# A fused two-attention transformer block on one core: max pass 28 slots ahead, own slots for three late preparations, and shift rows copied by GpSimd

### What does this kernel compute?

```python
x = x + attn_a(layernorm(x), qkv_w, qkv_b, out_w, out_b)      # softmax(q k / sqrt(16)) v, all 512 keys
x = x + ffn(layernorm(x), Wq, routers, leaf_values, Wout_w, Wout_b)
x = x + attn_b(layernorm(x), Wq, Wk, Wv, Wo)                   # rotary q and k, causal mask
x = x + ffn(layernorm(x), Wq, routers, leaf_values, Wout_w, Wout_b)

def ffn(x, ...):                    # 255 gates, 256 leaves
    gate = sigmoid((x @ Wq.T) @ routers.T)
    leaf_prob = product over the 8 levels of gate or 1 - gate
    return (leaf_prob @ leaf_values) @ Wout_w.T + Wout_b
```

### Which lines change?

LEAD goes from 24 to 28. For phases 1, 3 and 15 the preparations get slots of their own (LATE), and every step without an entry comes 9 slots later. The layer norm of phase 3 reads `x_plain` itself. The copies of the shift rows go from SyncE's program to GpSimd's, ahead of that slot's other GpSimd work.

```diff
--- before.py
+++ after.py
@@ -50,7 +50,7 @@
 STEPS = GROUPS * TILES
 SLOTS = STEPS * GROUP
 GROUP_SLOTS = SLOTS // GROUPS
-LEAD = 24
+LEAD = 28
 SHIFT_LAG = 2
 MIX_LAG = 8
 OUT_LAG = MIX_LAG + 1
@@ -104,6 +104,14 @@
     ("middle_q", 0, (), 21), ("middle_q", 1, (), 22), ("low_q", 0, (), 22), ("low_q", 1, (), 23),
 )
 
+LATE = {
+    ("moments", 0): ((), 0), ("moments", 1): ((), 1), ("spread", 0): ((), 1), ("normalize", 0): ((), 3),
+    ("normalize", 1): ((), 4), ("turn_normed", 0): ((6,), 7), ("turn_normed", 1): ((7,), 8),
+    ("heads_k", 0): ((9, 10), 10), ("heads_k", 1): ((11, 12), 12), ("heads_q", 0): ((15, 16), 16),
+    ("heads_q", 1): ((20, 20), 20), ("values", 0): ((26, 27), 28), ("values", 1): ((43, 45), 46),
+}
+LATE_BY = 9
+
 PREPARE_FIRST = (
     ("moments", 0), ("spread", 0), ("normalize", 0), ("moments", 1), ("spread", 1), ("normalize", 1),
     ("turn_normed", 0), ("turn_normed", 1), ("heads_k", 0), ("heads_k", 1), ("high_k", 0), ("heads_q", 0),
@@ -164,16 +172,25 @@
     return m in (1, AHEAD, PHASES - 1)
 
 
+def prepare_work(m):
+
+    for step, i, slots, slot in PREPARE_CAUSAL if causal(m) else PREPARE_PLAIN:
+        if not ready_late(m):
+            yield slots, slot, step, i
+        elif (step, i) in LATE:
+            yield *LATE[step, i], step, i
+        else:
+            yield slots, slot + LATE_BY, step, i
+
+
 def work_of(n):
 
     if n > 0:
         yield from ((slots, slot, step, i, n - 1) for step, i, slots, slot in FINISH)
     for m in range(max(n + 1, 1), min(n + 3, PHASES)):
-        for step, i, slots, slot in PREPARE_CAUSAL if causal(m) else PREPARE_PLAIN:
-            slots, slot = [(max(at, 0) if ready_late(m) else at) + SLOTS * (m - 1 - n) for at in slots], \
-                (max(slot, 0) if ready_late(m) else slot) + SLOTS * (m - 1 - n)
-            if 0 <= slot < SLOTS:
-                yield slots, slot, step, i, m
+        for slots, slot, step, i in prepare_work(m):
+            if 0 <= slot + SLOTS * (m - 1 - n) < SLOTS:
+                yield tuple(at % SLOTS for at in slots), slot % SLOTS, step, i, m
 
 
 def schedule(n):
@@ -411,7 +428,7 @@
 
             if n >= m:
                 return x_causal if causal(m) else x_plain
-            return x_in if not causal(m) else x_moved if m < PHASES - 1 else x_plain
+            return x_in if not causal(m) else x_plain if ready_late(m) else x_moved
 
         def kept(m):
 
@@ -439,23 +456,7 @@
                     sp.nop(nofuse=True)
                 sp.dma_start(x_again[:, :, :], one(x, element(m))).then_inc(on["x_again"], DMA)
 
-            def send_shift(n, slot):
-                n, unit, g, _, _ = score_unit(n, slot)
-                if not shift_due(n, unit):
-                    return
-                n, g = (n, g - 1) if g else (n - 1, GROUPS - 1)
-
-                sp.wait_ge(on["shift_row"], count.next("shift_row"))
-                sp.nop(nofuse=True)
-                sent = on["shift_sent0"] if g % 2 == 0 else on["shift_sent1"]
-                row = q_stack[n % 2][SHIFT_ROW:STACK_ROWS, GROUP * g:GROUP * (g + 1), :]
-                row = row.rearrange("o j (t b q) -> o (j t) b q", t=TILES, b=BLOCKS)
-                for b in range(BLOCKS):
-                    sp.dma_start(row[:, :, b, :], shift_rows[g % 2][COLS * b:COLS * b + GROUP * TILES, :])\
-                      .then_inc(sent, DMA)
-
             def core(n, slot):
-                send_shift(n, slot)
                 if slot == 0:
                     if n > 0:
 
@@ -563,8 +564,7 @@
                     count.add("stored")
 
             def opening():
-                for slot in range(-LEAD, 0):
-                    send_shift(0, slot)
+                pass
 
             def closing():
                 pass
@@ -612,7 +612,23 @@
             for s in range(2):
                 pool.dma_start(k_stack[s][SHIFT_ROW:STACK_ROWS, :, :], ones).then_inc(ones_set, DMA)
 
+            def send_shift(n, slot):
+                n, unit, g, _, _ = score_unit(n, slot)
+                if not shift_due(n, unit):
+                    return
+                n, g = (n, g - 1) if g else (n - 1, GROUPS - 1)
+
+                pool.wait_ge(on["shift_row"], count.next("shift_row"))
+                pool.nop(nofuse=True)
+                sent = on["shift_sent0"] if g % 2 == 0 else on["shift_sent1"]
+                row = q_stack[n % 2][SHIFT_ROW:STACK_ROWS, GROUP * g:GROUP * (g + 1), :]
+                row = row.rearrange("o j (t b q) -> o (j t) b q", t=TILES, b=BLOCKS)
+                for b in range(BLOCKS):
+                    pool.dma_start(row[:, :, b, :], shift_rows[g % 2][COLS * b:COLS * b + GROUP * TILES, :])\
+                      .then_inc(sent, DMA)
+
             def core(n, slot):
+                send_shift(n, slot)
                 step, r = slot // 4, slot % 4
                 if r == 3:
                     count.add("exp_done", GROUP)
@@ -690,6 +706,8 @@
 
             def opening():
                 pool.wait_ge(rest_loaded, DMA * len(REST))
+                for slot in range(-LEAD, 0):
+                    send_shift(0, slot)
 
             def closing():
                 pass
@@ -900,7 +918,7 @@
                 elif src is x_moved and i == 0:
 
                     dve.wait_ge(on["moved"], count.of("moved") * DMA)
-                elif n >= m or m == PHASES - 1:
+                elif n >= m or src is x_plain:
 
                     dve.wait_ge(on["x_ready"], count.of("x_ready"))
                 for t in (2 * i, 2 * i + 1):
```

### What did one profiled run look like?

The page is one execution under the profiler, slowest core; times in us unless marked ns, Lnnn a source line. Parts: engine busy times, 40 slices in busy tenths (PEclk is TensorE's granted clock), DMA queues, the critical chain, the costliest instruction groups (busy, mean ns, idle before and its releaser), DMA issues.

```text
span 1294.5 us, 18868 instructions
## 1 busy us (share of the span) xinstructions
PE 1128.0 (87%) x6160; PEld 559.3 (43%) x6160; DVE 925.2 (71%) x2599; ACT 722.7 (56%) x1457; POOL 304.7 (24%) x324
## 2 busy tenths in 40 slices
PE   5599997898997989969898899979899798898986
PEld 3133443454443454434543444435444344444444
DVE  3568685876986778857788668767698578766744
ACT  3066763666564754747556564656656465464551
POOL 3011102303241131502223022320324115252210
PEclk9599998999998999989999899989999898998988
DMA  7250400405013040322204140050401303021000
GB/s 206 51 115 17 98 17 17 131 1 131 2 54 110 18 99 1 92 73 55 61 1 138 27 114 1 6 158 1 114 2 43 105 18 98 1 62 38 18 1 33
DMA packets 67121, 75.33 MB, mean 58 GB/s; under 512 B 12464, under 2 KB 52816, under 8 KB 67024
## 3 DMA queue, kind: packets, MB, share of 16 engines
q1 hardware_dynamic: 66960, 74.09, 21.5%
q0 software_dynamic: 64, 0.03, 0.0%
HBM read 12.45 MB, written 4.19 MB: 13 GB/s over the span
## 4 chain that ended last, share of the span: by engine, by line
PE 51%; DVE 17%; SPq 8%; DMA 8%; issue 7%; ACT 4%; POOL 2%; DVEq 0%; POOLq 0%; ACTq 0%
PE ps_work L1180 13%; PE ps_out L1097 11%; PE ps_key L1073 10%; PE ps_max L1051 9%; DVE neg_max L812 6%; PE ps_work L1205 5%; DMA q_stack<-shift_rows 5%; SPq L454 3%; SPq L478 3%; DMA x_kept<-x_moved 3%; ACT probs L720 2%; PE ps_work L1151 2%; SPq L480 2%; DVE scratch L995 1%; DVE scratch L965 1%
## 5 line engine op out<-in xcount | busy, mean ns | idle before, releaser
L720 ACT ACTIVATE probs<-ps_key 128x512 f32<-128x512 f32 (+3 forms) x1024 | 514.4, 518 | 487.9 <-PE ps_key L1073 483.7
L812 DVE TENSOR_REDUCE neg_max<-ps_max 128x1 bf16<-128x512 f32 x512 | 338.9, 685 | 155.6 <-PE ps_max L1051 155.1
L1073 PE MATMUL ps_key<-q_stack,k_stack 97*128 97x512 bf16 (+3 forms) x1024 | 362.7, 357 | 89.3 <-DMA q_stack<-shift_rows 78.0
L1051 PE MATMUL ps_max<-k_stack,q_stack 96*128 96x512 bf16 (+3 forms) x1024 | 364.5, 359 | 31.1 <-DVE neg_max L812 13.6
L808 DVE CUSTOM_DVE_ANT_0 ps_max<-ps_max,mask_b 128x128 f32<-128x128 f32 (+3 forms) x512 | 248.5, 503 | 135.8 <-PE ps_max L1051 133.6
L1097 PE MATMUL ps_out<-probs,v_ones 128*32 128x512 f32 (+3 forms) x2048 | 241.2, 544 | 0.6 <-POOL probs L625 0.6
L1051 PEld LDWEIGHTS ps_max<-k_stack,q_stack 96*128 96x128 bf16 x1024 | 101.3, 99 | 297.0 <-DVE neg_max L812 111.4
L625 POOL TENSOR_SCALAR_AFFINE_SELECT probs<-probs 128x512 f32<-128x512 f32 x128 | 82.8, 647 | 506.1 <-ACT probs L720 505.5
L1073 PEld LDWEIGHTS ps_key<-q_stack,k_stack 97*128 97x128 bf16 x1024 | 102.3, 100 | 221.1 <-DMA q_stack<-shift_rows 87.7
L647 POOL TENSOR_TENSOR rstd<-variance,minus_half 128x4 f32<-128x4 f32 (+1 forms) x34 | 33.2, 975 | 297.4 <-DVE variance L920 266.6
L1151 PE MATMUL ps_work<-ident,scratch 128*128 128x128 f32 x384 | 67.2, 305 | 35.9 <-DVE scratch L937 22.9
(11 more groups left out here) (83 smaller groups left out, 1213.0 us busy)
## 6 DMA issues: line engine op xcount, KB each, us to landing
k_stack<-k_part SPq DMA_DIRECT2D x48, 256.0 KB
q_stack<-q_part SPq DMA_DIRECT2D x48, 256.0 KB
k_stack<-k_part SPq DMA_DIRECT2D x96, 128.0 KB
q_stack<-q_part SPq DMA_DIRECT2D x96, 128.0 KB
x_in<-in_x SPq DMA_DIRECT2D x8, 512.0 KB, 4.1
q_stack<-shift_rows SPq DMA_DIRECT2D x256, 1.0 KB, 1.7
x_again<-in_x SPq DMA_DIRECT2D x8, 512.0 KB, 4.0
x_moved<-x_plain SPq DMA_DIRECT2D x7, 512.0 KB, 3.4
```

Of the source, the lines that this page charges most:

```text
L720: act.activation(probs[step % RING][:, j, q0:T], ps_key[slot % 2][:, 0:T - q0], ACT.Exp, scale=SCALE).then_inc(on["exp_done"], 1)
L812: dve.tensor_reduce(out=dst, in_=src, axis=AX_X, op=ALU.max, negate=True)\
L1051: pe.matmul(dst[:, 0:keys], q_stack[n % 2][0:SPLIT_ROWS, h, P * qt:P * qt + P], k_stack[n % 2][0:SPLIT_ROWS, h, 0:keys], start=True, stop= ...
L1073: pe.matmul(ps_key[slot % 2][:, 0:T - q0], k_stack[n % 2][0:STACK_ROWS, h, P * kb:P * kb + P], q_stack[n % 2][0:STACK_ROWS, h, q0:T], star ...
```

### How fast was the old version?

| | before |
|---|---|
| time, median of 3 | 1295.37 us (1293.68 to 1297.98) |
| profiled execution: its time / span | 1296.21 / 1294.5 us |
| mean granted TensorE clock | 0.931 |
| TensorE matmul busy | 1128.0 us (87%) |
| VectorE busy | 925.2 us (71%) |
| ScalarE busy | 722.7 us (56%) |
| GpSimd busy | 304.7 us (24%) |
| one max of a plain tile (L812) | 685 ns |
| shift copies: issues, KB each, issue to landing | 256, 1.0 KB, 1.7 us (median) |
| chain that ended last: DMA `q_stack<-shift_rows` / SyncE queue L454 | 5% / 3% |

### What did the forecast say?

TensorE was taken to bound the kernel, busy 1128.0 of 1294.5 us. 78 us gained (65 and 13), 26 lost to uncovered waits, other costs partly within that share: about -50 us, so 1243 us, range 1215 to 1272.

### What happened to the run time?

The edit saved 4.2% of the run time.

The kernel after takes 1241.8 us (1237.74 to 1247.75), the one before 1296.67 us in the same comparison: a ratio of 0.958, 95% interval 0.952 to 0.964, or 4.2% faster.

What follows compares the result with a forecast made beforehand.

Steps and rivals of the forecast that it cites:

- 60 to 70 of the 78.0 us of waits: TensorE's by-key matmuls waiting for the copied shift row: 60 to 70 of 78 us were expected to go.
- Leaving SyncE's queue: Shift copies queued behind SyncE's stack copies, the last landing 4.38 us after issue instead of 1.7; the change takes them out.
- the 7.2 us estimated: Four shift copies on GpSimd: 4 x 0.6 us issue plus 4.8 us landing, fitting into about 12 us before the row's use.
- The late slots were to gain 10 to 15 us: Late preparations no longer pile up at slot 0: 10 to 15 of 22.9 us of transposes' waits for normalized rows go.
- the cost of the late stacks: Late stacks end only four slots before the max pass wants them, costing 2 to 5 us.
- GpSimd was to lose about 2.4 us per row: In causal phases GpSimd's loss delays rotation products and so the maxima, costing 5 to 10 us in all.
- The four score units more at the start: Four more score units before slot 0, paced by VectorE at 0.685 us, cost about 2.5 us.
- About a third of the gain: Removed waits uncover waits for VectorE, 71% busy; about a third of the 78 us gained, 26 us, is lost.
- The prediction's way to the other side: GpSimd behind its own work, rows landing after 12 us in most groups: about 1320 us; slower given 0.10.

### Why the time came out as predicted, and the cause did not

The main cause of the measured 4.2% is the max pass running 28 slots ahead instead of 24. That constant alone took 1228.5 us, a ratio of 0.945 to the kernel before in the same comparison, and left no TensorE wait for `shift_rows`, of 78.0 us before. The other two parts add nothing to it: together they give part of it back, since the whole change is at 0.958.

The forecast was 1243 us, and the time was 1241.8. That closeness is luck, as the steps behind it fared worse than the sum:

- The prediction saw the row's copies late behind SyncE's stack copies and expected 60 to 70 of the 78.0 us of waits to go, as the copies leave SyncE's queue and have ten slots instead of six. All 78.0 went. But it led with the issuer, and this step misplaced the cause. With GpSimd issuing and 24 slots of lead the kernel took 1295.8 us (0.997) and 53.2 us of waits stayed. With 28 slots and the late slots, SyncE or GpSimd as the issuer made no measurable difference (0.962 and 0.958, overlapping intervals).
- Leaving SyncE's queue was to free the row. Two things held it. One is a pause: at slot 23 of phases 4, 6, 8, 10 and 12, SyncE issues a copy to `x_kept` and waits 7.6 to 9.2 us before its next issue; the five longest waits, 43 of the 78.0 us, lie behind it. The lead moves the row for slot 32 from slot 26 to slot 22 in SyncE's program, ahead of the pause. With the pause moved behind that row instead, and 24 slots of lead, the kernel took 1266.3 us (0.975) and 52.4 us of row waits stayed. The other is the transfer: while stack copies were under way the row's copies landed late whoever issued them, after 3.5 to 4.5 us from SyncE and 4.8 to 5.2 from GpSimd for the same row of phase 5. Four more slots, about 4.8 us, covered what was left: with them no row wait stayed. That the stack copies slow the row's is read from this coincidence; no run took them away.
- A copy issued by GpSimd was taken to land after 4.8 us, from two copies of 16 KB at the start of the kernel. The 256 shift copies of 1 KB landed after a median of 1.5 us, as against 1.7 from SyncE, so for most rows 4 x 0.5 + 1.5 = 3.5 us, half of the 7.2 us estimated. For the row of phase 5 that TensorE waited for with GpSimd issuing at 24 slots the estimate came near, as it landed beside stack copies: 4 x 0.5 + 4.9 = 6.9 us. The two agree by chance.
- The late slots were to gain 10 to 15 us of the 22.9 us of waits for normalized rows. Those waits fell by 15.0 us, but the prediction counted this as gain where it was exchanged: the max pass waits 7.7 us in phase 2 and 6.5 in phase 14 for stacks that are finished later and wanted sooner. At 28 slots of lead the late slots cost 1.7% of the time before (0.945 to 0.962, SyncE issuing in both); at 24, where the stacks are wanted at slot 40 and not 36, they gained 15 us (1295.8 to 1280.8, GpSimd issuing in both). The mis-sized term is the cost of the late stacks, put at 2 to 5 us; the two waits alone make 14.2 us.
- GpSimd was to lose about 2.4 us per row, and that to cost 5 to 10 us in causal phases. It issued the copies in 126.2 us, 2.0 us per row. With 28 slots no cost can be measured. With 24 slots five stretches, each from slot 21 of an odd phase (3 to 11) to slot 21 of the next, grew by 32.0 us together; 19.0 of them are one wait of 3.8 us in each, for a maximum that stood behind a VectorE operation held up beside GpSimd's products.
- The four score units more at the start were to cost 2.5 us. ScalarE's first copy of `ps_out`, at slot 21 of phase 0, came at 85.5 us instead of 90.0; no cost is seen.
- About a third of the gain was to be lost to uncovered waits, 26 us, for VectorE. The size is near and the place is not: waits for maxima and exponentials rose by 16.4 us, and the larger part is the 32.7 us more for the last `q_stack` copies. Of these, 19.1 us went when SyncE's pause was moved behind those copies, and the kernel then took 1219.0 us (0.938).
- TensorE's busy time was put at no change. It fell by 8.9 of the 48.5 us, at a granted clock of 0.956 instead of 0.931; with 28 slots alone it fell by 16.5 of 65.9 us, at 0.957.

The prediction's way to the other side, rows that land too late in most groups because GpSimd stands behind its own work, did not come: no wait for a row stayed. Its sum does not give its figure either: 64 waits of 3 us are 192 us where 78.0 stood, so about 1410 us and not 1320.

So two errors cancelled: the lead alone was worth about 70 us (1300.1 to 1228.5), where all parts together were given 50, and the late slots took some 20 us back, where they were counted as a gain.

What stays open: why the late slots cost the 1.7% in full. Take the profiled runs with and without them, SyncE issuing and 28 slots in both, and measure from slot 21 of one phase to slot 21 of a later one. From phase 1 to 3 they differ by 7.2 us, 3.9 of TensorE's idle time and 3.3 of its busy time, and from phase 13 to 15 by 4.3 us; the medians of the two comparisons, with different chips, lie 18.5 us apart. The late slots alone, with 24 slots and SyncE, were not run.

### What carries over to other kernels?

When a transfer is late, look at what its issuing engine does right before it: the 8 us between two of SyncE's issues were a blocking wait in its program, and moving that wait by three slots gained 2.5% where another issuer gained 0.3%. Look also at how long the transfer itself takes at that place, and not at its median: the row for slot 16 of phase 5 landed after 3.5 to 5.2 us, the median row after 1.5 to 1.7. A change in lead also moves the deadline of everything that feeds the leading pass, so look at the copies that land just ahead of it. And when three edits come together, time each alone: here the lead gave 5.5%, the issuer gave nothing that could be measured with it, and the late slots took back 1.7%.

### What did the runs show of the hardware?

With GpSimd issuing the copies at 24 slots of lead, a VectorE operation on two SBUF operands (386.03 us) started 0.26 us before GpSimd's four products, each 1.25 to 1.29 us, and ended only after the last of them, after 5.75 us; the slowest run of the same line in the kernel before took 1.64 us. The Trainium skill, page "SBUF — State Buffer", section "SBUF: two separate sides", says that a VectorE operation with two SBUF inputs and a GpSimd operation that reads SBUF cannot hold the shared pair of ports together: the one that starts first has it for its whole instruction, and the other is blocked. The trace agrees that one is fully held up, and shows more than one instruction's length: four GpSimd instructions in a row went ahead of an operation whose record starts before them. It happened seven times in that run, each time with the VectorE operation starting just before the first of the four products. In the kernel before, and after, where the same operation started in the middle of a product, it got in behind that product: 1.45 us from 377.50 us on in the kernel before, with the last two products still to come. What decides between the two is not shown.

GpSimd's copies of 1.0 KB were issued in 0.48 us (median) and landed 1.5 us after issue, SyncE's in 0.59 and 1.7 us. The Trainium skill, page "DMA: Bandwidth & Descriptors", section "Specifications", gives a first-byte latency of about 1 us for a transfer from GpSimd and about 0.6 us for one from SyncE. From issue to landing these rows show no such gap.

While stack copies were under way, four 1 KB copies landed 3.5 to 4.5 us after issue from SyncE and 4.8 to 5.2 us from GpSimd, against medians of 1.7 and 1.5 us. That the stack copies are the reason is inferred from such coincidences.
